# Keys and values of the second attention projected ahead, a third bank for turned exponentials, and another form of the routing

## What was changed

Keys and values of all 16 batches are kept in SBUF (`KeysAndValues`). The context is loaded as a whole at the beginning, and TensorE projects batch by batch during the first `route` (batches 0 to 8) and the first `run_tiles` (9 and 10 ahead of the tiles, 11 to 15 behind them); ScalarE moves the results and adds the keys' bias, and the values' bias is a matmul of one row. `attention1` then projects queries only. GpSimd clears the padded values in four parts. The turned exponentials go through three banks, and the third turn stands ahead of the output projection. In both `route`s the weights are loaded ahead of the normed rows, the TensorE warm-up no longer waits for the router, one filler matmul is given per two batches, ScalarE does the scaling by block number (one instruction per choice), the table of experts is counted on TensorE instead of VectorE, and fewer VectorE steps make the last indices.

```diff
+            sp.dma_start(keep.ctxT[:], a["ctxT"].rearrange("b (k p) t -> p b k t", p=P)).then_inc(keep.weights_loaded, 16)
...
 
+class KeysAndValues:
+    IN_ROUTE, IN_TILES = 10, 2
+    def __init__(self, nc, m):
+        self.nc = nc
+        self.kT = m.sb("kT", [P, NB, D // P, P])
+        self.vpad = m.sb("vpad", [P, NB, H1, 32])
+        self.cleared, self.projected, self.moved = m.sems("kv_cleared kv_projected kv_moved")
+    def clear(self, group):
+        self.nc.gpsimd.memset(self.vpad[:, U * group:U * group + U].rearrange("p b h d -> p (b h d)"), 0.0)\
+            .then_inc(self.cleared, 1)
+    def project(self, pe, keep, j, bank, after=None):
+        nc, KT = self.nc, D // P
+        if after is not None:
+            pe.wait_ge(self.moved, after + 1)
+        for o in range(KT):
+            for k in range(KT):
+                nc.tensor.matmul(bank[:, o * P:o * P + P], keep.wkT[:, k, o * P:o * P + P], keep.ctxT[:, j, k, :],
+                                 start=(k == 0), stop=(k == KT - 1))
+        for k in range(KT):
+            nc.tensor.matmul(bank[:, D:2 * D], keep.ctxT[:, j, k, :], keep.wvT[:, k, :], start=(k == 0), stop=False)
+        nc.tensor.matmul(bank[:, D:2 * D], keep.ones[0:1, :], keep.bvb[0:1, :], start=False, stop=True).then_inc(self.projected, 1)
+    def move(self, act, keep, j, bank):
+        nc = self.nc
+        act.wait_ge(self.projected, j + 1)
+        for k in range(D // P):
+            nc.scalar.activation(self.kT[:, j, k, :], bank[:, k * P:k * P + P], ACT.Identity, bias=keep.bk[:, k:k + 1])
+        whole = self.vpad[:, j]
+        dst = bass.AP(whole.tensor, whole.offset, [list(whole.ap[0]), [64, 8], [32 + HD1, 2], [1, HD1]])
+        act.wait_ge(self.cleared, j // U + 1)
+        nc.scalar.activation(dst, bank[:, D:2 * D].rearrange("p (m e d) -> p m e d", m=8, e=2), ACT.Copy)\
+            .then_inc(self.moved, 1)
...
-        psE = [m.psum(f"psE{i}", [P, 4, P]) for i in range(2)]
+        psE = [m.psum(f"psE{i}", [P, 4, P]) for i in range(EBANKS)]
-        psKV = m.psum("psKV", [P, 2, D])
...
-                nc.scalar.activation(ET[:, 4 * c:4 * c + 4, :], psE[c % 2][:], ACT.Copy).then_inc(eT_ready, 1)
+                nc.scalar.activation(ET[:, 4 * c:4 * c + 4, :], psE[(4 * b.j + c) % EBANKS][:], ACT.Copy).then_inc(eT_ready, 1)
...
-            def bias_kv(b):
-                dve.wait_ge(kv_proj, b.after(1, 1))
-                if not known_first(b, 1):
-                    dve.wait_ge(k_spread, b.after(1, 0))
-                for k in range(KT):
-                    last = nc.vector.tensor_scalar(kT[:, k, :], psKV[:, 0, k * P:k * P + P], bk[:, k:k + 1], None, ALU.add)
-                last.then_inc(k_biased, 1)
-                if not known_first(b, U):
-                    dve.wait_ge(av_done, b.after(2, AV_FREE + 2 - 2 * U))
-                whole = vpad[:, b.u]
-                dst = bass.AP(whole.tensor, whole.offset, [list(whole.ap[0]), [64, 8], [32 + HD1, 2], [1, HD1]])
-                nc.vector.tensor_tensor(dst, psKV[:, 1, :].rearrange("p (m e d) -> p m e d", m=8, e=2),
-                                        bvb[:].rearrange("p (m e d) -> p m e d", m=8, e=2), ALU.add).then_inc(v_ready, 1)
...
-                bias_kv(b)
...
-            def project_kv(b):
-                pe.wait_ge(ctx_loaded[b.u], b.t * 16 + 16)
-                if not known_first(b, 1):
-                    pe.wait_ge(k_biased, b.after(1, 0))
-                    pe.wait_ge(v_ready, b.after(1, 0))
-                for o in range(KT):
-                    for k in range(KT):
-                        nc.tensor.matmul(psKV[:, 0, o * P:o * P + P], wkT[:, k, o * P:o * P + P], ctxT[:, b.u, k, :],
-                                         start=(k == 0), stop=(k == KT - 1))
-                for k in range(KT):
-                    last = nc.tensor.matmul(psKV[:, 1, :], ctxT[:, b.u, k, :], wvT[:, k, :], start=(k == 0), stop=(k == KT - 1))
-                last.then_inc(kv_proj, 1)
...
-                if not (known_first(b, 1) and c < 2):
-                    pe.wait_ge(eT_ready, b.after(4, c - 1))
+                if not (known_first(b, 1) and c < EBANKS):
+                    pe.wait_ge(eT_ready, b.after(4, c + 1 - EBANKS))
...
-                    last = nc.tensor.transpose(psE[c % 2][:, h, :], E[:, v, 4 * c + h, :], keep.ident[:])
+                    last = nc.tensor.transpose(psE[(4 * b.j + c) % EBANKS][:, h, :], E[:, v, 4 * c + h, :], keep.ident[:])
...
-                    pe.wait_ge(v_ready, b.after(1, 1))
...
-                        last = nc.tensor.matmul(psN[32 * i:32 * i + 32, o, :], vpad[:, b.u, h, :], ET[:, h, :],
+                        last = nc.tensor.matmul(psN[32 * i:32 * i + 32, o, :], vpad[:, b.j, h, :], ET[:, h, :],
...
             def weigh(b, between=None):
                 transpose_e(b, 0)
                 transpose_e(b, 1)
+                transpose_e(b, 2)
                 if between:
                     between()
-                transpose_e(b, 2)
+                transpose_e(b, 3)
                 weigh_values(b, 0)
-                transpose_e(b, 3)
                 weigh_values(b, 1)
 
             weigh(b0)
...
+            sp.dma_start(cfg.wup[:], a[cfg.name + "up"]).then_inc(cfg.weights_loaded, 16)
+            sp.dma_start(cfg.wdown[:], a[cfg.name + "down"]).then_inc(cfg.weights_loaded, 16)
             sp.wait_ge(s_xn, NB)
...
-            sp.dma_start(cfg.wup[:], a[cfg.name + "up"]).then_inc(cfg.weights_loaded, 16)
-            sp.dma_start(cfg.wdown[:], a[cfg.name + "down"]).then_inc(cfg.weights_loaded, 16)
...
+            if kv:
+                kv.clear(0)
             layernorm_gpsimd(nc, pool, veps, rstd, minus_half, s_const, s_veps, s_rstd)
...
-                                             (block_nos, [[P, NB], [NB * P, K]], 0, 0),
+                                             (blocks_no, [[P, NB], [TOKENS, K]], 0, 0),
...
-            pool.wait_ge(numbered, 1)
-            for b in range(NB):
-                pool.wait_ge(marked, b + 1)
-                nc.gpsimd.tensor_tensor(is_tile[:, b % MB, 2], is_tile[:, b % MB, 0],
-                                        block_nos[:, b, :].unsqueeze(2).broadcast_to([P, K, NT]), ALU.mult).then_inc(blocks_marked, 1)
+            if kv:
+                for group in range(1, NB // U):
+                    kv.clear(group)
...
+            if kv:
+                kv.move(act, keep, 0, psKV[0])
             for b in range(NB):
...
+            if kv:
+                kv.move(act, keep, 1, psKV[1])
             act.wait_ge(shifted_ready, 1)
             nc.scalar.activation(ex[:], shifted[:], ACT.Exp).then_inc(ex_ready, 1)
+            if kv:
+                for j in range(2, 6):
+                    kv.move(act, keep, j, psKV[j % 2])
             act.wait_ge(numbered, 1)
             for b in range(NB):
                 act.wait_ge(marked, b + 1)
-                nc.scalar.activation(is_tile[:, b % MB, 1], is_tile[:, b % MB, 0], ACT.Copy, scale=number[:, 0:1])\
-                    .then_inc(tokens_marked, 1)
+                nc.scalar.activation(is_tile[:, b % MB, 1], is_tile[:, b % MB, 0], ACT.Copy, scale=number[:, 0:1])
+                for k in range(K):
+                    last = nc.scalar.activation(is_tile[:, b % MB, 2, k], is_tile[:, b % MB, 0, k], ACT.Copy,
+                                                scale=float(P * b + TOKENS * k))
+                last.then_inc(tokens_marked, 1)
+                if kv and b in (7, 11, 15):
+                    j = 6 + (b - 7) // 4
+                    kv.move(act, keep, j, psKV[j % 2])
...
-            pe.wait_ge(router_loaded, 32 if cfg.biased else 16)
...
-            stay_awake(14)
+            if kv:
+                kv.project(pe, keep, 0, psKV[0])
+            stay_awake(6 if kv else 14)
...
             for b in range(NB):
...
+                if b == 0:
+                    pe.wait_ge(router_loaded, 32 if cfg.biased else 16)
...
-                stay_awake(1)
+                if b % 2 == 0:
+                    stay_awake(1)
...
+            if kv:
+                kv.project(pe, keep, 1, psKV[1])
+                kv.project(pe, keep, 2, psKV[0], after=0)
             pe.wait_ge(chosen_ready, 1)
-            nc.tensor.matmul(psR[:], keep.tri[:], chosen_bf[:], start=True, stop=False, skip_group_check=True)
+            nc.tensor.matmul(psR, keep.tri[:], chosen_bf[:], start=True, stop=False, skip_group_check=True)
             for b in range(NB - 1):
...
             for b in range(NB):
-                last = nc.tensor.matmul(psC[:], keep.ones_bf[:], chosen_bf[:, b, :], start=(b == 0), stop=(b == NB - 1))
+                last = nc.tensor.matmul(psC, keep.ones_bf[:], chosen_bf[:, b, :], start=(b == 0), stop=(b == NB - 1))
             last.then_inc(counted, 1)
+            pe.wait_ge(table_ready, 1)
+            nc.tensor.matmul(psT[0][0:1].rearrange("p k t -> p (k t)")[:, 0:NRUN], keep.ones_bf[0:NE, 0:1], past[:],
```

(107 more changed lines are left out.)

## The computation

```python
def _L1_xattn_ref(x, cond, mask, wq, bq, wk, bk, wv, bv, wo, bo):
    q = _w8a8_linear(x, wq, bq).reshape(B, N, H, D).transpose(0, 2, 1, 3)
    k = (cond @ wk.T + bk).reshape(B, L, H, D).transpose(0, 2, 1, 3)
    v = (cond @ wv.T + bv).reshape(B, L, H, D).transpose(0, 2, 1, 3)
    scores = jnp.einsum('bhnd,bhld->bhnl', q, k) * inv_sqrt_d + mask[:, None]
    attn = jax.nn.softmax(scores, axis=-1)
    o = jnp.einsum('bhnl,bhld->bhnd', attn, v)
    return _w8a8_linear(o.transpose(0, 2, 1, 3).reshape(B, N, C), wo, bo)
...
x = x + jnp.tanh(g_xattn[0]) * _L0_xattn_ref(_layernorm(x), ctx, ...)
x = x + jnp.tanh(g_ffn[0]) * _L0_ffn_ref(_layernorm(x), ...)   # top 2 of 16 experts
x = x + jnp.tanh(g_xattn[1]) * _L1_xattn_ref(_layernorm(x), ctx, ...)
x = x + jnp.tanh(g_ffn[1]) * _L1_ffn_ref(_layernorm(x), ...)   # top 4 of 16 experts
```

## Baseline

| | before |
|---|---|
| median of 3 runs | 1091.83 us (1090.07 to 1096.15) |
| profiled execution | 1092.65 us, span 1090.7 us |
| busy, TensorE (PE) | 791.0 us, 73% |
| busy, VectorE (DVE) | 758.1 us, 70% |
| busy, ScalarE (ACT) | 568.5 us, 52% |
| busy, GpSimd (POOL) | 466.0 us, 43% |

### One profiled run, no edit

The page is one execution under the profiler, slowest core; times in us unless marked ns, Lnnn a source line. Parts: engine busy times, 40 slices in busy tenths (PEclk is TensorE's granted clock), DMA queues, the critical chain, the costliest instruction groups (busy, mean ns, idle before and its releaser), DMA issues. The chain is left out here.

```text
span 1090.7 us, 21291 instructions
## 1 busy us (share of the span) xinstructions
PE 791.0 (73%) x6374; PEld 503.6 (46%) x6375; DVE 758.1 (70%) x2468; ACT 568.5 (52%) x1479; POOL 466.0 (43%) x575
## 2 busy tenths in 40 slices
PE   2698888888883598750578888756349999999950
PEld 1233333333352243320245454435238999999940
DVE  7988878888158422257756777636977788788768
ACT  2046665667622444544468888842226556556522
POOL 5634443341021557743213232312245666667634
PEclk9769999999875769985779999978559999999985
DMA  7857765662015223342000000004912222222339
GB/s 248 178 113 160 138 118 117 130 133 45 3 59 193 64 79 94 99 146 87 8 15 23 16 23 9 1 1 173 417 60 70 90 91 89 89 87 93 89 123 306
DMA packets 106265, 111.18 MB, mean 102 GB/s; under 512 B 10448, under 2 KB 97376, under 8 KB 105440
## 3 DMA queue, kind: packets, MB, share of 16 engines
q1 hardware_dynamic: 91056, 76.46, 26.2%
q0 software_dynamic: 11520, 31.47, 9.3%
q10 hardware_dynamic: 3616, 2.36, 0.9%
HBM read 75.07 MB, written 35.19 MB: 101 GB/s over the span
## 5 line engine op out<-in xcount | busy, mean ns | idle before, releaser
L495 ACT ACTIVATE a_E<-a_psB 128x512 f32<-128x512 f32 x256 | 145.6, 597 | 94.5 <-PE a_psB L685 78.7
L550 DVE TENSOR_REDUCE a_nm<-a_psA 128x2 f32<-128x512 f32 x256 | 165.6, 686 | 34.4 <-PE a_psA L655 33.7
L1918 PE MATMUL L_t_psG<-L_t_xT,L_t_wtile 128*128 128x128 f32 x1280 | 159.5, 278 | 1.7 <-ACT L_t_xT L1682 1.7
L1918 PEld LDWEIGHTS L_t_psG<-L_t_xT,L_t_wtile 128*128 128x128 f32 x1280 | 153.9, 193 | 12.6 <-issue 10.5
L1652 POOL DMA_INDIRECT L_results<-L_t_y,L_target x120 | 119.2, 993 | 73.2 <-DVE L_t_y L1835 51.5
L1646 POOL DMA_INDIRECT L_t_x<-L_normed,L_source x120 | 116.6, 972 | 66.1 <-PE L_t_psX L1904 41.9
L685 PE MATMUL a_psB<-a_qstk,a_kstk 60*128 60x256 bf16 x512 | 96.2, 287 | 21.7 <-ACT a_E L495 20.0
L655 PE MATMUL a_psA<-a_kstk,a_qstk 60*128 60x256 bf16 x512 | 100.8, 297 | 3.4 <-DMA a_kstk<-a_stack 2.7
L961 ACT ACTIVATE a_E<-a_S,a_nmax 128x128 f32<-128x128 f32 x256 | 98.7, 392 | 0.0
L1709 ACT ACTIVATE L_t_wtile<-L_wup 128x1024 f32 x80 | 83.5, 1045 | 21.8 <-issue 12.6
L701 PE MATMUL a_psND<-a_E,a_vpad 128*32 128x256 f32 x1024 | 87.1, 415 | 9.8 <-issue 9.2
(11 more groups left out here) (253 smaller groups left out, 1792.3 us busy)
## 6 DMA issues: line engine op xcount, KB each, us to landing
L_t_rows<-L_results SPq DMA_DIRECT2D x24, 512.0 KB, 4.6
a_stack<-a_hi SPq DMA_DIRECT2D x32, 192.0 KB, 2.6
a_qstk<-a_stack SPq DMA_DIRECT2D x32, 192.0 KB
a_kstk<-a_stack SPq DMA_DIRECT2D x32, 192.0 KB
a_stack<-a_mid SPq DMA_DIRECT2D x32, 128.0 KB, 2.4
L_normed<-L_r_xn SPq DMA_DIRECT2D x2, 2048.0 KB, 8.3
L_wdown<-in_L_down SPq DMA_DIRECT2D x1, 4096.0 KB, 35.0
L_wup<-in_L_up SPq DMA_DIRECT2D x1, 3072.0 KB, 17.1
```

What stands on the lines that cost most here:

```text
L495: nc.scalar.activation(E[:, c % 8], psB[c % 2][:], ACT.Exp, scale=SCALE0).then_inc(b_exp, 1)
L550: nc.vector.tensor_reduce(nm[:, v, tt, 4 * k + e:4 * k + e + 3:2], score_bank(b, c)[:], AX.X, ALU.max, negate=True).then_inc(a_max, 1)
L1918: last = nc.tensor.matmul(psG[b.u][:, f * P:f * P + P], wtile[:, b.u % 2, k, f * P:f * P + P], xT[:, b.u % 2, k, :], start=(k == 0), stop= ...
```

## Expected

The prediction took a ring of waits, 11.3 us per batch with no engine full, to bound the steady second attention. Its terms, -17 - 9 + 1.5 + 2 + 7 + 1.5 = -14, gave 1077 us, range 1060 to 1093.

## Timing with the edit

| | before | after |
|---|---|---|
| median | 1088.84 us (1080.2 to 1096.15, 14 runs) | 1104.93 us (1093.36 to 1128.97, 14 runs) |
| profiled execution | 1092.65 us, span 1090.7 us | 1101.56 us, span 1099.8 us |
| busy, TensorE | 791.0 us, 73% | 811.6 us, 74% |
| busy, VectorE | 758.1 us, 70% | 731.2 us, 66% |
| busy, ScalarE | 568.5 us, 52% | 594.7 us, 54% |

The account below looks back on a forecast made before the run.

Parts of the forecast that it names:

- Second attention, 17 us shorter: Second attention: 12 us off over fourteen batches by the third bank and about 5 us in the start-up, together 17 us.
- The mechanism of the third bank: Second attention: with a third bank ScalarE's four copies of turned exponentials run back to back, 0.85 us less per batch.
- mostly fill gaps of the ring: Steady second attention: key and value projection, 14.6 us of TensorE over seven batches, and bias steps were counted as nothing.
- the ring: Steady second attention: chain of waits through scores, masking, quantising, turning, weighing and scores again, 11.3 us per batch.
- its strongest rival: Second attention: TensorE's clock falls to 0.7 without projections, 1.5 us a batch or more, about 1098 us; no own chance.
- all slower outcomes together: Whole kernel: slower than before, chance 0.12, against faster 0.77 and within 0.5% 0.11.
- Start-up of the second attention, 5 us: Start of second attention, where VectorE and TensorE wait for each other: removed projection and bias steps bring about 5 us.
- First route 1.5 us longer: First route: ScalarE's four moves ahead of the marks and two among them outweigh the start's gain, ending 1.5 us later.
- Ahead of the first tile, 2 us: Before the first experts' tiles: projecting batches 9 and 10 delays the first tile by 2 us.
- Behind the tiles, 7 us: After the first tiles: five projections of over 2 us each and their moves delay ScalarE's scaling of results by 7 us.
- Second route, 9 us shorter: Second route: 4.5 from warm-up and fillers, 2.5 from the expert table, 1 from the tail, 1 from the marking loop.
- The context's 2 MB at the start, 1.5 us: Kernel start: loading the context's 2 MB in the crowded start costs 1.5 us.

## Review

### Why the prediction was wrong

It said 1077 us (1060 to 1093), faster. Measured were 1104.93 us, 1.38% slower than before. The main cause: work that was hidden in the second attention's gaps was moved to places where it is not hidden, which costs 27.3 us there, and the third bank's gain in the second attention (14.7 us) was lost, because without those matmuls TensorE's clock falls (15.5 us). With the projections of fifteen batches left out the kernel took 1076.72 us, 30 us less than the changed kernel by the ratios to before (0.9861 and 1.0138); with twelve unread matmuls per batch put back into the second attention it took 1091.58 us, 18 us less (0.9976). With only the new form of both routes the kernel took 1065.06 us, a ratio of 0.9738, so the keys and values ahead and the third bank together cost some 44 us against that kernel.

- **Second attention, 17 us shorter: this step failed.** It grew by 0.9 us (236.4 to 237.3). The mechanism of the third bank was right and its size nearly: 0.85 us a batch and 12 us were forecast, and at full clock it is worth 11.07 - 10.10 = 0.97 us a batch and 14.7 us (236.5 us with unread matmuls and two banks, 221.8 with unread matmuls and three). What failed was the sentence that the projections "mostly fill gaps of the ring, so in the steady part I count nothing for them". It is right of their time: a batch takes 10.10 us with matmuls of their shapes in it, and 10.08 without any in the one batch of the changed kernel in which the clock stayed at 1.00. It is wrong of their effect: they kept TensorE active. Without them the mean granted clock of the stage's steady middle went from 0.99 to 0.81, a turn of exponentials from 275 to 390 ns, and a batch from 10.10 to 12.03 us; that is 15.5 us of the stage, and it eats the 14.7 of the bank. The prediction had named this as its strongest rival, with 1.5 us or more a batch over its own ring, and it measured 1.9; all slower outcomes together had a chance of 0.12, which was too little, as in the start-up of this same stage the clock was already 0.69 in the kernel before (501 to 574 us).
- **Start-up of the second attention, 5 us: mis-sized.** From the stage's start to the first output row the profile shows 73.0 us before and 71.1 after, 2 us, at a clock of 0.57 instead of 0.69. With the unread matmuls put back it took 74.6 us with three banks and 73.2 with two.
- **First route 1.5 us longer: mis-sized by far.** It grew by 10.4. The new form of the route alone saves 8.0 (42.9 against 50.9). One projection and GpSimd's clears put 4.6 us on it (47.5 us in the kernel with one projection), and the other projections 13.8; kernels with all of them took 59.7 to 64.2 us here, so each of these is known to a few microseconds. The prediction counted ScalarE's moves and not the matmuls that they wait for: two of the three projections ahead of the marks' sums take 4.9 us each at the lower clock (2.08 + 1.91 + 1.22, overlapping), and VectorE stood 10.03 us for free buffers.
- **The clears had no term.** GpSimd's three clears took 5.28 us while VectorE scaled the normed rows, and the eight scalings took 8.14 us instead of 2.83. The Trainium skill ("SBUF — State Buffer", Who interferes with whom) says that a `tensor_scalar` in one of VectorE's 2-port modes and a GpSimd instruction block each other by a shared pair of ports, one for the whole of the other. The 5.3 us that VectorE lost beside 5.28 us of clears agree.
- **Ahead of the first tile, 2 us:** measured 3.3. Two projections stand there on TensorE ahead of the first turn of gathered rows; with them left out the stretch took 4.6 us, as before.
- **Behind the tiles, 7 us:** measured 10.5. The term had the right chain, projections, moves, then ScalarE's scaling; the late start (19.1 us after the last product instead of 7.7, 11.4 more) was carried through nearly whole.
- **Second route, 9 us shorter:** 7.1, and 8.2 with the routes' new form alone. Right in kind.
- **The context's 2 MB at the start, 1.5 us:** the first scores began at 43.9 us instead of 40.4, but the first attention as a whole wasn't longer (304.3 and 308.6 us), so no sum of it can be read.

With the measured terms, +0.9 +10.4 +3.3 +10.5 -7.1 -0.3 gives +17.7 us; by the ratio it is 15. Not settled: the new form of the routes alone gave 28 us by its ratio and 16.2 by its stages; why the clock falls in fewer batches with two banks and no projections (0.93, four of eleven batches) than with three (0.81, ten of eleven); and what three banks would give with the true projections in the second attention, whose results had the PSUM bank that the third one took.

### What to carry to other kernels

Before you take matmuls out of a stage where they only fill gaps, look at the granted clock there: if TensorE waits in each round, they may be what holds the clock up, and a stage limited by TensorE's turns and scores then gets longer with less work in it. Time both parts of a change of this kind apart, the shorter ring with the matmuls still in, and the matmuls out. Work that is moved ahead needs gaps at its new place too: here fifteen projections cost 27 us in a route and behind tiles, where each stood in front of what others waited for, and next to nothing in the steady batches where they had been (10.10 us with such matmuls, 10.08 without at full clock).

### What the runs showed of the hardware

- Unread work put on TensorE shortened a stage: 22.9 us of matmuls more over eleven batches, and 10.10 us instead of 12.03 per batch. Without them the clock went to 0.50 and back to 1.00 in ten of eleven batches, and the one batch without a fall took 10.08 us.
- With the projections gone, the kernel with the shorter ring had the lower clock: 0.93 with two banks and 0.81 with three.
- The matmul of one row that adds the values' bias (1 x 128 by 1 x 256, fp32, two instructions) took 0.69 us at full clock and 1.22 at the lower, no small part of the 2.6 and 4.9 us of a whole projection.
- Three GpSimd clears of 128 x 2048 fp32 cost VectorE as much time as they took themselves, 5.3 us.
